# One core's decoder layer: GpSimd's three tensor operations moved to VectorE, routing in fewer steps, the opening reordered

### Which function is being tuned?

```python
def layer(x, ctx, ...):                # x, ctx: (32, 128, 256)
    x = x + attn(_layernorm(x))        # 16 "heads" of width 16; z = softmax(q^T k / sqrt(16)) over channels, then v, then Wo
    x = x + xattn(_layernorm(x), ctx, ctx)
    x = x + ffn(_layernorm(x))
    return x

def xattn(q, k, v):                    # 8 heads of 32, per sequence of 128
    i = [q,k,v] @ Wi^T + b ; f = [q,k,v] @ Wf^T + b
    csum = cumsum(log_sigmoid(f))
    Dt = csum[i] - csum[j] + i[j], masked to j <= i ; max_d = max_j Dt
    C = (q k^T) * exp(Dt - max_d) / sqrt(32)
    H = C v / (max(|sum_j C|, exp(-max_d)) + 1e-6)
    return per_head_norm(H) * gn_w + gn_b

def ffn(h):                            # 16 experts, 256 -> 512 -> 256, top 4 of each row
    probs = softmax(h @ router_w + router_b)
    topw, topi = top_k(probs, 4); topw /= sum(topw)
    return sum over the 4 experts of topw * (gelu(h @ w1 + b1) @ w2 + b2)
```

### Which lines change?

- In the cross stage, the head norms' factor (`h_fw`), the bias on the residual (`seq + gnb`) and the addition of the heads to the residual (`seq + h_n`) are done by VectorE and no longer by GpSimd. GpSimd keeps the row tag, the ticks and the scatters, and gets a sum over 128x16 (`r_seen`).
- Routing: the router's bias is added by a product with the identity, ScalarE copies the logits out, negates the maximum and sums the four exponentials; the counts of earlier sequences and the regions' bases enter the places as two more products in the same PSUM tile, in place of VectorE's additions; the weights are one `scalar_tensor_tensor`.
- VectorE's order in a step is rearranged, and drains stand between groups of operations, in place of some drains and some waits on its own semaphores.
- The six products over zeros at the head of each cross step are gone. 14 of them stand at the start of the kernel and 6 in the second step of attention.
- The opening: the first pair of sequences and `wqk` are loaded ahead of the other constants, each weight has its own semaphore and is split into parts in its turn, large clears are made by GpSimd in attention's steps 2 to 4, and VectorE's casts of constants are spread over steps 3 to 5.

```diff
 MAX_TILES = TOKENS * TOP_K // ROWS + EXPERTS
 OUT_ROWS = TOKENS + ROWS
 CROSS_LAGS = 6
-FILLERS = 6
 NORMS = 2 + X_HEADS
...
 
         @block.sync
         def _(sp):
-            sp.dma_start(cst[:], consts).then_inc(ld_cst.sem, 16)
 
             def load_x(p, u):
                 sp.dma_start(res[:, bass.ds(2 * p, 2), :], x_v[:, bass.ds(2 * p, 2), :]).then_inc(ld_x[u].sem, 16)
 
             load_x(0, 0)
+            sp.dma_start(wqk[:], w_qk_t.rearrange("(c p) n -> p c n", p=P)).then_inc(ld_wa[0].sem, 16)
+            sp.dma_start(ident, consts[:, C_ID:C_ID + P]).then_inc(ld_id.sem, 16)
             load_x(1, 1)
-            sp.dma_start(wqk[:], w_qk_t.rearrange("(c p) n -> p c n", p=P)).then_inc(ld_wa.sem, 16)
-            sp.dma_start(wv[:], w_v_t.rearrange("(c p) n -> p c n", p=P)).then_inc(ld_wa.sem, 16)
-            sp.dma_start(wo[:], w_o_t.rearrange("(c p) n -> p c n", p=P)).then_inc(ld_wa.sem, 16)
+            sp.dma_start(wv[:], w_v_t.rearrange("(c p) n -> p c n", p=P)).then_inc(ld_wa[1].sem, 16)
+            sp.dma_start(cst[:, P:C_END], consts[:, P:C_END]).then_inc(ld_cst.sem, 16)
+            sp.dma_start(wo[:], w_o_t.rearrange("(c p) n -> p c n", p=P)).then_inc(ld_wa[2].sem, 16)
             with sp.Fori(1, PAIRS // 2) as k:
                 for u in range(2):
 
...
                     pool.tensor_tensor(a_var[:], a_mv[:, :, 1], eps[:, 0:2], ALU.add).then_inc(a_norm.sem, 1)
                     pool.wait_ge(a_norm.sem, a_norm.at(i, 1))
                     pool.tensor_tensor(a_rstd[:], a_var[:], half[:, 0:2], ALU.pow).then_inc(a_norm.sem, 1)
+                if isinstance(i, int) and i == 2:
+                    pool.memset(c_x[:], 0.0).then_inc(cleared.sem, 1)
+                if isinstance(i, int) and i == 3:
+                    pool.memset(pay[:], 0.0).then_inc(cleared.sem, 1)
+                    pool.memset(pad[:], 0.0).then_inc(cleared.sem, 1)
+                if isinstance(i, int) and i == 4:
+                    for k in range(4):
+                        pool.memset(b2_r[k][:].bitcast(F32), 0.0).then_inc(cleared.sem, 1)
+                    pool.memset(gw_t[:], 0.0).then_inc(cleared.sem, 1)
 
             skewed(pool, PAIRS, 4, attention)
...
                                ).then_inc(added[k].sem, 16)
 
             def cross(i, w, on, half_, quarter_):
-                v = (w + 1) % 2
-                if on(3):
-                    pool.wait_ge(rsqrt.sem, rsqrt.at(i))
-                    if has(i - 4):
-                        pool.wait_ge(h_scale.sem, h_scale.at(i - 4))
-                    pool.tensor_tensor(h_fw[:].rearrange("p (h d) -> p h d", d=X_DH),
-                                       n_rstd[:, 2:].rearrange("p (h a) -> p h a", a=1)
-                                       .to_broadcast([P, X_HEADS, X_DH]),
-                                       gnw[:].rearrange("p (h d) -> p h d", d=X_DH), ALU.mult
-                                       ).then_inc(h_factor.sem, 1)
                 if on(5):
-                    if isinstance(i, int) and i >= SEQS:
-                        pool.wait_ge(scatter[(w + 3) % 4].sem, scatter[(w + 3) % 4].at(quarter_(5) - 1))
-                    pool.tensor_tensor(pay[:, (w + 3) % 4, C_ROW:C_ROW + 1].bitcast(I32), rows_id[:, bass.ds(i - 5, 1)],
+                    slot = (w + 3) % 4
+                    pool.wait_ge(ln3_x.sem, ln3_x.at(i - 5))
+                    pool.tensor_tensor(h_tick[0:1, w:w + 1], half[0:1, 0:1], half[0:1, 0:1], ALU.add)
+                    pool.tensor_tensor(pay[:, slot, C_ROW:C_ROW + 1].bitcast(I32), rows_id[:, bass.ds(i - 5, 1)],
                                        zero_id[:], ALU.add).then_inc(tagged.sem, 1)
-                if on(1):
-                    pool.wait_ge(ln2_q.sem, ln2_q.at(i - 1))
-                    pool.tensor_tensor(seq(i - 1), seq(i - 1), gnb[:], ALU.add).then_inc(bias_in.sem, 1)
-                if on(3):
-                    pool.wait_ge(bias_in.sem, bias_in.at(i - 3))
-                    if has(i - 8):
-                        pool.wait_ge(scatter[w].sem, scatter[w].at(quarter_(8)))
-                    pool.wait_ge(h_scale.sem, h_scale.at(i - 3))
-                    pool.tensor_tensor(h_tick[0:1, w:w + 1], half[0:1, 0:1], half[0:1, 0:1], ALU.add)
-                    pool.tensor_tensor(seq(i - 3), seq(i - 3), h_n[:], ALU.add).then_inc(h_out.sem, 1)
-                if on(5):
+                    pool.wait_ge(place.sem, place.at(i - 5))
+                    pool.tensor_tensor(r_seen[:], r_seen[:], r_maskb[:], ALU.add).then_inc(seen.sem, 1)
                     pool.wait_ge(tagged.sem, tagged.at(i - 5))
                     pool.wait_ge(dest.sem, dest.at(i - 5))
                     pool.tensor_tensor(x_tick[0:1, bass.ds(i - 5, 1)], half[0:1, 0:1], half[0:1, 0:1], ALU.add)
                     for k in range(TOP_K):
-                        pool.indirect_dma_start(routed, bass.IndirectOffsetOnAxis(ap=r_dst[:, (w + 3) % 4, k:k + 1], axis=0),
-                                                pay[:, (w + 3) % 4, :], None).then_inc(scatter[(w + 3) % 4].sem, 16)
+                        pool.indirect_dma_start(routed, bass.IndirectOffsetOnAxis(ap=r_dst[:, slot, k:k + 1], axis=0),
+                                                pay[:, slot, :], None).then_inc(scatter[slot].sem, 16)
 
...
         @block.vector
         def _(dve):
 
+            dve.memset(ones_bf[:], 1.0).then_inc(warm.sem, 1)
+            dve.memset(fill_bf[:], 0.0).then_inc(warm.sem, 1)
             dve.memset(x_am[:], 0.0).then_inc(setup.sem, 1)
             dve.memset(x_hl[:].bitcast(F32), 0.0).then_inc(setup.sem, 1)
             dve.memset(v_c[:], 1.0 / TAU).then_inc(setup.sem, 1)
-            dve.memset(c_x[:], 0.0).then_inc(setup.sem, 1)
-            dve.memset(pay[:], 0.0)
-            dve.memset(pad[:], 0.0)
-            dve.memset(ones_bf[:], 1.0)
...
                         dve.wait_ge(a_norm.sem, a_norm.at(i - 1))
                     dve.drain()
                     for b in range(2):
                         dve.bn_aggr(a_mv[:, b], a_stat[:, b]).then_inc(a_stats.sem, 1)
-                if on(1):
+
+                def low_x():
                     dve.wait_ge(a_th.sem, a_th.at(i - 1))
                     if has(i - 2):
                         dve.wait_ge(a_v.sem, a_v.at(i - 2))
                     dve.tensor_tensor(a_xl[:].rearrange("p c b i -> p (c b i)"), ps_t[:, :],
                                       a_xh[:].bitcast(F32).rearrange("p c b i -> p (c b i)"), ALU.subtract
                                       ).then_inc(a_tc.sem, 1)
-                if isinstance(i, int) and i in (1, 2):
-                    split_wa(i - 1)
-
-            def split_wa(i):
-                for k in ((0, 1) if i == 0 else (2,)):
-                    dve.wait_ge(wa_hi.sem, wa_hi.at(0, k + 1))
-                    w, hi, lo = ((wqk, wqk_hi, wqk_lo), (wv, wv_hi, wv_lo), (wo, wo_hi, wo_lo))[k]
-                    dve.tensor_tensor(lo[:], w[:], hi[:].bitcast(F32), ALU.subtract).then_inc(wa_lo.sem, 1)
+
+                if isinstance(i, int) and i == 1:
+                    for c in range(CH):
+                        dve.wait_ge(wa_hi.sem, wa_hi.at(0, c + 1))
+                        dve.tensor_tensor(wqk_lo[:, c], wqk[:, c], wqk_hi[:, c].bitcast(F32), ALU.subtract
+                                          ).then_inc(wa_lo.sem, 1)
+                    low_x()
+                    stats()
+                    dve.wait_ge(wa_hi.sem, wa_hi.at(0, 3))
+                    dve.tensor_tensor(wv_lo[:], wv[:], wv_hi[:].bitcast(F32), ALU.subtract).then_inc(wa_lo.sem, 1)
+                else:
+                    if on(0):
+                        stats()
+                    if on(1):
+                        low_x()
+                if isinstance(i, int) and i == 2:
+                    dve.wait_ge(ld_cst.sem, ld_cst.at(0))
+                    dve.wait_ge(wa_hi.sem, wa_hi.at(0))
+                    dve.tensor_tensor(wo_lo[:], wo[:], wo_hi[:].bitcast(F32), ALU.subtract).then_inc(wa_lo.sem, 1)
+                if isinstance(i, int):
+                    constants(i)
 
             skewed(dve, PAIRS, 4, attention)
 
...
                 dve.tensor_tensor(gw_t[:, CH:, out_], gw[:, CH:2 * CH, heads_], gw[:, 2 * CH:3 * CH, heads_], ALU.add)
             dve.drain().then_inc(setup.sem, 1)
-            dve.tensor_copy(r_base[:], cst[:, C_BASE:C_BASE + EXPERTS]).then_inc(setup.sem, 1)
-            dve.drain()
 
             def count_tiles():
 
-                dve.tensor_tensor(t_cnt[:], r_base[:], cst[:, C_BASE:C_BASE + EXPERTS], ALU.subtract)
-                dve.tensor_copy(t_end[:], r_base[:])
+                dve.wait_ge(counted.sem, counted.at(0))
+                dve.tensor_copy(t_cnt[:], ps_pos)
+                dve.tensor_tensor(t_end[:], ps_pos, cst[:, C_BASE:C_BASE + EXPERTS], ALU.add)
                 dve.drain()
                 dve.tensor_tensor(t_cmp[:], t_cnt[:].rearrange("p (e a) -> p e a", a=1)
```

(187 more changed lines are left out.)

6 lines of the change are left out of this document (1 added, 5 removed).

### Where does the old version spend its time?

How to read it: one execution, slowest core, us unless ns; L and a number is a source line. 1 busy time by engine, 2 the same in 40 slices (tenths; PEclk the granted TensorE clock), 3 DMA queues, 4 the chain that set the end, 5 groups by cost and what they waited for, 6 DMA issues and landing times.

```text
span 1039.7 us, 26667 instructions
## 1 busy us (share of the span) xinstructions
PE 919.9 (88%) x7093; PEld 860.7 (83%) x7125; DVE 690.4 (66%) x2156; ACT 579.4 (56%) x1595; POOL 486.9 (47%) x649
## 2 busy tenths in 40 slices
PE   3999979999999999997177879998999999899995
PEld 3999968888787878786076879997999999799995
DVE  6777746888888888887426565555556565465553
ACT  2555536655555555554154556665666675465663
POOL 1111101366565656565613445554555655545555
PEclk9999989999999999997578999999999999999998
DMA  6400001142222222221445665565556574555554
GB/s 199 118 0 0 1 11 50 61 133 100 91 98 91 98 91 98 91 98 68 142 139 139 136 158 86 87 137 117 92 103 124 102 176 82 98 126 86 92 88 54
DMA packets 114594, 100.36 MB, mean 97 GB/s; under 512 B 31136, under 2 KB 105904, under 8 KB 114544
## 3 DMA queue, kind: packets, MB, share of 16 engines
q0 software_dynamic: 26976, 38.03, 19.8%
q1 hardware_dynamic: 76340, 47.07, 16.5%
q10 hardware_dynamic: 11228, 14.70, 4.3%
HBM read 52.82 MB, written 46.92 MB: 96 GB/s over the span
## 4 chain that ended last, share of the span: by engine, by line
PE 38%; DVE 23%; DMA 13%; issue 11%; DVEq 5%; POOL 3%; ACT 3%; ACTq 1%; SPq 1%; POOLq 1%
PE psum L1197 27%; DMA out_rows<-e_y,e_idx 12%; DVE x_m L880 2%; DVE x_am L861 2%; DVE e_y L932 2%; PE psum L1378 2%; PE psum L1319 2%; PE psum L1259 1%; DVE x_ncs L845 1%; DVE w_parts L753 1%; DMA xt_rows<-routed_rows 1%; PE psum L1207 1%; PE psum L1343 1%; DVE x_c L842 1%; DVE x_c L824 1%
## 5 line engine op out<-in xcount | busy, mean ns | idle before, releaser
L1197 PE MATMUL psum<-e_xh,w_parts 128*128 (+1 forms) x1152 | 246.6, 287 | 26.7 <-DVE e_xl L918 19.3
L617 POOL DMA_INDIRECT out_rows<-e_y,e_idx x144 | 236.8, 1644 | 58.9 <-issue 54.7
L1197 PEld LDWEIGHTS psum<-e_xh,w_parts 128*128 128x128 f32 x1152 | 196.6, 194 | 30.0 <-issue 30.0
L1197 PE MATMUL psum<-w_parts,e_hh 128*128 128x256 f32 x1152 | 219.1, 286 | 2.2 <-DVE e_hl L924 2.2
L1135 ACT ACTIVATE e_h<-psum,e_b 128x256 f32<-128x256 f32 x288 | 132.9, 475 | 130.4 <-PE psum L1197 119.5
L1197 PEld LDWEIGHTS psum<-w_parts,e_hh 128*128 128x128 f32 x1152 | 176.8, 189 | 3.5 <-DVE e_hl L924 3.4
L1197 PE MATMUL psum<-e_xl,w_parts 128*128 (+1 forms) x576 | 164.3, 285 | 0.0
L1197 PE MATMUL psum<-w_parts,e_hl 128*128 128x256 f32 x576 | 161.2, 280 | 0.0
L604 POOL DMA_INDIRECT routed_rows<-pay,r_dst x128 | 124.8, 975 | 46.3 <-issue 46.0
L918 DVE TENSOR_TENSOR e_xl<-psum,e_xh 128x512 f32 (+1 forms) x73 | 50.5, 691 | 139.2 <-ACT e_xh L1128 139.2
L616 POOL TENSOR_TENSOR tick<-half 1x1 f32 (+1 forms) x144 | 44.1, 307 | 197.9 <-DVE e_y L932 168.5
(11 more groups left out here) (190 smaller groups left out, 1933.0 us busy)
## 6 DMA issues: line engine op xcount, KB each, us to landing
xt_rows<-routed_rows SPq DMA_DIRECT2D x73, 256.0 KB
w_in<-w ACTq DMA_DIRECT2D x28, 512.0 KB
routed_rows<-pad SPq DMA_DIRECT2D x16, 288.0 KB
res<-x SPq DMA_DIRECT2D x16, 256.0 KB, 2.8
c_t<-ctx_t SPq DMA_DIRECT2D x32, 128.0 KB, 2.1
c_x<-ctx_t SPq DMA_DIRECT2D x128, 32.0 KB
out_rows<-res SPq DMA_DIRECT2D x32, 128.0 KB
xt_meta<-routed_rows SPq DMA_DIRECT2D x73, 32.0 KB
```

The source lines that it names most:

```text
L617: pool.indirect_dma_start(out, bass.IndirectOffsetOnAxis(ap=e_idx[k][:], axis=0), e_y[k][:], None, compute_op=ALU.add).then_inc(added[k].s ...
L1197: mm = pe.matmul(out_, a, b, start=(first and n == 0), stop=(last and n == len(todo) - 1))
```

### What were the times without the change?

| | before |
|---|---|
| median of 3 runs | 1050.45 us (1044.7 to 1051.39) |
| the profiled execution's own time | 1041.77 us |
| its span | 1039.7 us |
| PE (TensorE matmuls) busy | 919.9 us, 88% |
| DVE (VectorE) busy | 690.4 us, 66% |
| ACT (ScalarE) busy | 579.4 us, 56% |
| POOL (GpSimd) busy | 486.9 us, 47% |
| mean granted TensorE clock | 0.957 of full speed |

### What was predicted before the run?

VectorE was taken to bound steady cross steps, falling from 10.35 to 9.4 us: about 26 us over 27 steps. With 1 us in each of five early steps, 4 in the tail and 5 to 6 in the opening, about 40: 1010 us (990 to 1030).

### What happened to the run time?

New time over old: 0.947, so faster.

The changed kernel takes 993.2 us (median of 4 runs, 991.7 to 1006.7) against 1048.5 us before (1044.7 to 1051.4): ratio 0.947, 95% interval 0.942 to 0.952. The profiled execution of before took 1041.8 us, less than any of its timed runs, so the two traces differ by 47.5 us where the medians differ by 55. The changed kernel's run of 1006.7 us had a mean granted clock of 0.945, against 0.958 to 0.965 in its other three; the median counts it, the ratio doesn't, and no trace of it was kept.

What follows compares the result with a forecast made beforehand.

Steps and rivals of the forecast that it cites:

- VectorE sets the pace before, TensorE in the steps without routing: Cross stage before: VectorE paces steady steps of 10.35 us, busy 9.03; TensorE limits the first steps, busy 9.84 of 10.
- The move costs VectorE 1.25 us a step and gives back 1.4 in contention: Steady cross steps: three 128x256 operations from GpSimd add 1.25 us to VectorE; ending GpSimd's contention returns 1.4 us.
- The sum: VectorE at 9.4 us a step, TensorE below it: Steady cross steps: VectorE 10.35 + 1.25 - 0.8 - 1.4, or 9.4 us; TensorE, losing about 1.25 of zeros, stays below.
- Routing in fewer steps gives 0.8 us a step: Cross-stage routing: VectorE gives up small operations near 0.16 us each, about 0.8 us a step.
- The clock falls without the zeros: 0.04: Cross stage: without zeros TensorE has gaps, clock halves, steps reach 12 us or more, kernel near 1070 us; chance 0.04.
- The opening, 5 to 6 us: Kernel start: with loads ordered and clears moved, TensorE's first split product starts near 11 us, not 16.88, saving 5 to 6.
- The early steps, 5 us: Five cross steps before the steady ones, where TensorE is the limit: 1 us saved in each.
- the tail, 4: Cross stage's tail, where GpSimd's arithmetic queues behind its scatters: some 4 us saved.

### Why was the prediction right in its outcome, and where a step of it failed?

Forecast: 1010 us (990 to 1030), faster with 0.93. Measured: 993.2 us, inside the range near its low end. The gain was 55 us where 40 were forecast.

The main cause of the 55 us: VectorE's chain in a cross step, which set the pace at 10.2 us, became shorter than TensorE's. TensorE is then never idle (72.22 of 72.30 us busy in eight steady steps, against 73.58 of 80 us before, zeros included), holds the full clock by its real work, and can drop its products over zeros, which gives steps of 9.03 us. Three runs show that the zeros can go only behind the shorter VectorE chain. With the zeros taken out of the old kernel alone it took 1057 to 1077 us, slower than before (1043 to 1055), its clock near half from 200 to 240 us and 0.60 to 0.75 from 400 us on. With the zeros put back into the new kernel it took 1021.1 us: they are worth 28 us there. With three additions of 128x256 elements, whose results nothing reads (1.25 us in all), put on VectorE in each step of the new kernel, TensorE's work untouched, it took 1085.3 us, its clock at 0.65 in the mean from 280 to 320 us, where the new kernel has 1.00.

Point by point:

- *VectorE sets the pace before, TensorE in the steps without routing.* Right for the steady steps: without the zeros the old kernel's steps at the full clock stayed at 10.22 us, against 10.21 with them.
- *The move costs VectorE 1.25 us a step and gives back 1.4 in contention.* The mechanism was right, the size was off. The move alone, in the old kernel, took steps from 10.21 to 9.69 us, so it netted 0.52 and not 0.15. The reason is in the traces: beside x_m (844 to 281 ns) and its scan (826 to 414), r_me (394 to 174), n_mr (375 to 162) and the scan of x_ncs (548 to 415) were stretched too, 1.5 us together; and the three operations, which start before the one ahead of them ends, cost less than their length: 0.31, 0.34 and 0.46 us by the distances between the starts of their neighbours, 1.1 in all and not 1.25. The difference, 0.4, is near the half microsecond measured. Every VectorE operation that GpSimd's stretched has two inputs in SBUF. h_n, of the same 256 elements but with an input in PSUM, kept its length: with the three operations back on GpSimd in the new kernel it ran wholly beside one of them and took 425 ns, as without them, while the scan of x_am, which started 0.40 us before the end of a GpSimd operation there, took 0.85 us and not 0.41. The Trainium skill, "SBUF — State Buffer", section "SBUF: two separate sides", has one port pair that the two engines share and that one instruction holds for its whole length; an instruction of VectorE with two SBUF inputs needs it against one of GpSimd that reads SBUF. The traces agree in these operations.
- *The sum: VectorE at 9.4 us a step, TensorE below it.* This is the step that failed. The limit after the change is TensorE, at 9.03 us; VectorE's chain has dropped below it. The sum took the move at 0.15 in place of 0.52; with the measured one it is 9.0. How far VectorE lies below TensorE was not measured; an estimate from the run with the three additions (steps of 10.03 us, less 1.25) is 8.8 us or a little more. TensorE's own chain was never summed: in the new kernel it is 10.12 us with the zeros put back, and they are 1.09 of it. These terms, with those below, make 47.5 us in the traces against 40 forecast. The other 7.5 of the 55 belong to no term of the forecast: the profiled execution of before took 1041.8 us, its timed runs 1048.5 in the median, and among twelve of them measured later the fastest, 1043.2, had a mean clock of 0.955 and the slowest, 1055.0, one of 0.945.
- *Routing in fewer steps gives 0.8 us a step.* Not refuted: for VectorE, from 9.69 us with the move alone to 9.03 or less is at least 0.66, the new order of its work included. But while the zeros stay it gives nothing and even takes back some of the move's gain, because TensorE then sets a step of 10.12 us (routing gives it two small products more): with all but the zeros' removal the kernel took 1021.1 us, and the move (21.3 us alone) with the opening (8.2 alone) would by themselves give about 1019. Its worth is that it lets the zeros go.
- *The clock falls without the zeros: 0.04.* It didn't happen in the steady steps of the profiled execution (clock 1.00), but it was nearer than 0.04 says, and that the new kernel escapes it was not worked out ahead. It happened in both kernels in which VectorE set steps of 10 us or more and TensorE had no zeros (the old kernel without them, the new one with the three additions), and, for three steps, in the new kernel with only the three operations back on GpSimd (1009.3 us, steady steps of 9.30). Nor are the zeros a full cure: with them the old kernel had a clock of 0.50 twice for 3.4 us in the cross stage, and with only the opening changed it had it for 13.7 us and again for 3.4. The Trainium skill, "TensorE: Matmul & The Clock Gate", section "What's actually happening", describes a gate on the array's clock with a half and a full rate that follows how busy the engine has been; the longer VectorE chain, which brought the half rate back with TensorE's work unchanged, agrees with that. But the busy share alone doesn't tell when: the old kernel without zeros kept 1.00 from 270 to 403 us with TensorE busy 83 to 88% of the time (in stretches of 20 us).
- *The opening, 5 to 6 us.* The opening alone, in the old kernel, gave 8.2 us (1040.2 against 1048.5). I had the first product at 11 us; it starts at 9.25. I also left out that the 24 first products took 6.66 us before, and the next 24 took 4.46; with products over zeros ahead of them the first 24 take 4.46 too, from 9.25 us on in the new kernel.
- *The early steps, 5 us, and the tail, 4.* The first five intervals between steps gave 2.3 us and not 5 (45.6 to 43.3 us); why the zeros free less there than their length is open. The tail, from the last x_m to the first expert product, gave 6.1, of which the move alone gave 4.7.

Not tried: the move without the zeros and without the new routing. So how much of the routing change was needed to keep TensorE full is open.

### What carries over to other kernels?

Products over zeros cost nothing while another engine sets the pace (steps of 10.21 us with them, 10.22 without), and here they held the clock for most of the stage, not for all of it; they cost their full length (1.09 us of 10.12 here) once TensorE is the limit. So shorten the other engine first, then take them out, and look at the granted clock by stretch after each of the two: either edit alone can make the kernel slower or hide its gain. When an operation of few elements takes twice what one of many does, look for what the neighbour engine does at that moment, and count every stretched operation in the step, down to those of two elements.

### What did the runs show of the hardware that was not expected?

- The old kernel without zeros kept the clock at 1.00 from 280 to 400 us with TensorE busy 83 to 88% of the time, and had 0.52 from 200 to 240 us; the new kernel with the longer VectorE chain had 0.65 from 280 to 320 us, though in its steps at the full clock TensorE is busy 9.14 of 10 us. What tips it is left open.
- Half-rate spells came back in a fixed pattern: in the new kernel with the three additions the clock was 0.50 from 292.2 to 326.3 us and from 346.8 to 353.6, and the steps from 292.2 us on took 13.1, 16.3, 13.4, 10.05 and 12.2 us in place of 10.03; the same lengths came again eight steps later, and the first two of them a third time.
- The stretch by a GpSimd operation isn't tied to one VectorE operation. It hit x_m at 844 ns in the kernel before, and x_hl at 878 ns (285 when left alone) where the order had changed.
